# A windowed linear attention rebuilt from products of normed tokens with themselves, in a two-layer attention kernel

## The chip, the cores and the metric

The kernel runs on one core of a Trainium2 chip. The metric is device time in microseconds (us) of one execution; lower is better. A core has five engines that run their own instruction streams and meet only at semaphores: PE (matrix products, into PSUM), DVE (elementwise and reductions), ACT (elementwise functions with scale and bias), POOL (small elementwise work in SBUF) and SP, which issues the DMAs here.

## The reference, cut to what matters

`x` is 4 images of 128 channels x 64 x 64 pixels, float32. Layer 0 is a group norm, full softmax attention over the 4096 pixels of each image, an output projection and a residual. Layer 1 takes the pixels as tokens and does two things, each with a residual: a linear (softmax-free) attention over windows, then a mixture of 8 experts of which 2 are taken for each token. The change concerns the linear attention only:

```python
def _L1_attn_ref(x, Wq, bq, Wk, bk, Wv, bv):       # x = layer norm of the tokens, 4 x 4096 x 128
    bs, w = 256, 256                                # blocks of 256 queries
    nb, halo = S // bs, w - 1
    W = bs + 2 * halo                               # window: the block and 255 tokens on either side
    q, k, v = x @ Wq.T + bq, x @ Wk.T + bk, x @ Wv.T + bv
    # k and v are padded with zeros at the ends of an image and cut into windows of W rows
    attn = einsum('bnqh,bnkh->bnqk', q_blk, k_win) / sqrt(D)
    return einsum('bnqk,bnkh->bnqh', attn, v_win)
t = t + _L1_attn_ref(_ln_t(t), ...)                 # _ln_t: layer norm over the 128 channels, no weights
```

Without a softmax, a block's output is its queries times one 128 x 128 matrix, the sum of k v^T over its window. That sum is made of per-block sums; a window takes all of its own block and all but one edge token of each neighbour.

## The kernel before, in words

The 4 images are cut into 32 chunks of 512 tokens (two blocks of 256). Time is cut into slots. Each chunk has 16 score slots: in one of them PE multiplies 128 queries with 1024 keys (six products of 512 columns, in three fp16 passes, line 1019), DVE takes the negative maximum (776), ACT exponentiates (514); five slots later ACT and DVE split the probabilities into a high and a low fp16 part (525, 786) and SP transposes them by DMA; from twelve slots later PE multiplies them with the values, twelve products of 256 columns in each slot (1037 to 1039). The scores alternate between two PSUM banks, so PE starts the scores of slot k when ACT has exponentiated those of slot k-2 (`bank_free`).

Everything behind layer 0's attention is "side work", spread over the slots by a table written out by hand, `STEPS`: a step has a lag in chunks and a slot j of 0 to 15, and each engine, having done its part of the main loop in that slot, runs the side steps that are due (`DUE`, `side`). The instructions of each engine keep this order. `CLOSER` replaces the table's entries for the last three chunks. When score slots have ended, the loop runs on for the remaining side steps: this is called the tail below.

The second attention is this part of the side work, for chunk m, with its slots in the table before:

- `turn0` to `back0` (lag 1, slots 1 to 6): PE transposes the 512 tokens into the one PSUM bank `ps0`, ACT sums and squares them (four pieces each), POOL makes reciprocal root and offset (`ln_rsqrt`), ACT scales (`ln_scale`) into `y`, PE transposes back (`turn_norm`) and ACT stores the normed tokens, channels first, in `y` (`ln_store`).
- `pair0`, `pair1` (slots 7, 8): PE multiplies each 128 tokens with the joined key and value weights (`l1_keys_values`, line 1065); DVE adds the biases and stores keys in `k3` and values in `v3` (797, 799).
- `queries` (slot 9): PE makes the queries (1058), ACT stores them with their bias (570), and POOL makes two copies of the values with one edge token set to zero (`mask_edges`, 409).
- `block0`, `block1` (slots 10, 11): PE multiplies the keys of a block with its values and the two masked copies (1075, 384 columns); DVE adds the three sums into a ring of window sums, `mst` (`add_windows`, 816 and 821).
- `sums` (lag 2, slot 12): ACT scales the two finished window sums into `mcur` (578).
- `attend` (lag 2, slot 13): PE multiplies them with the queries (1085); DVE adds the residual.

In the same slots PE runs eight pairs of gate spread and expert product (`spread0` to `expert7`, 1127 and 1131, slots 0 to 8), the router (slot 9), the query projection of the next chunk (slot 14) and more transposes. All of these share `ps0`, `ps1` and `ps2`.

In the first chunk `centre` multiplies expert and router weights with a centring matrix in three steps (slots 8, 10 and 12).

Of the kernel before, what the change touches and what calls it, by code (L numbers as in the profile page):

```python
# [5 lines left out]
def conv_attn_hybrid_kernel(nc, x, norm_w, norm_b, wq, bq, wk, bk, wv, bv_rows, wo, bo,  # L6
# [9 lines left out]
    P = 128  # L16
# [34 lines left out]
    with ctx:  # L51
# [6 lines left out]
        def sem(name):  # L58
# [62 lines left out]
        q1 = sb("q1", [P, 2, T])  # L121
        k3 = sb("k3", [P, 4, P])
        v3 = sb("v3", [P, 4, 3, P])
# [43 lines left out]
        l1_q_made, l1_q_stored, l1_kv_made, l1_kv_stored, edges_masked, block_summed, window_added = (  # L167
            sem(n) for n in ("l1_q_made", "l1_q_stored", "l1_kv_made", "l1_kv_stored", "edges_masked",
                             "block_summed", "window_added"))
        window_scaled, attended, t1_ready, logits_made, gate_step, exps_made = (  # L170
            sem(n) for n in ("window_scaled", "attended", "t1_ready", "logits_made", "gate_step", "exps_made"))
# [22 lines left out]
        def side_slot(n):  # L194
# [16 lines left out]
                 "pair0": (1, 7), "pair1": (1, 8), "queries": (1, 9), "block0": (1, 10), "block1": (1, 11),  # L211
                 "sums": (2, 12), "attend": (2, 13), "turn1": (2, 15), "sums1": (3, 0), "mean1": (3, 0), "squares1": (3, 3),
# [7 lines left out]
                  LAST - 1: {"sums": (2, 12), "attend": (2, 12), "turn1": (2, 13), "sums1": (2, 13), "mean1": (2, 13),  # L220
# [3 lines left out]
                  LAST: {"sums": (1, 13), "attend": (1, 14), "turn1": (2, 0), "sums1": (2, 0), "mean1": (2, 0),  # L224
# [125 lines left out]
        def _(pool):  # L350
# [31 lines left out]
            def ln_rsqrt(k, m):  # L382
# [19 lines left out]
                if k == 0:  # L402
                    pool.wait_ge(rsqrt_step[0], RSQRT_STEPS * (m + 1))
                    nc.gpsimd.tensor_tensor(noff[:, :], nmean[0][:, :], s[3], ALU.mult).then_inc(offset_made, 1)

            def mask_edges(m):
                pool.wait_ge(l1_kv_stored, 2 * m + 2)
                for s in (0, 1):
                    last = nc.gpsimd.tensor_tensor(v3[:, :, 2 * s, :], v3[:, :, 1, :],
                                                   edges[:, s, :].unsqueeze(2).to_broadcast([P, 4, P]), ALU.mult)  # L410
                last.then_inc(edges_masked, 1)
# [25 lines left out]
            def side(due):  # L437
# [6 lines left out]
                for m in due.get("queries", []):  # L444
                    mask_edges(m)
# [20 lines left out]
        def _(act):  # L466
# [89 lines left out]
            def ln_scale(m):  # L556
                act.wait_ge(offset_made, m + 1)
                for u in range(4):
                    part = slice(u * P, (u + 1) * P)
                    last = nc.scalar.activation(y[:, part], xt[0][:, part], ACT.Identity, scale=rsm[0][:, 3, u:u + 1],  # L560
                                                bias=noff[:, u:u + 1])
                last.then_inc(scaled, 1)

            def ln_store(m):
                act.wait_ge(norm_turned, m + 1)
                nc.scalar.activation(y[:, :], ps0[:, :], ACT.Copy).then_inc(normed, 1)

            def l1_query(m):
                act.wait_ge(l1_q_made, m + 1)
                nc.scalar.activation(q1[:, m % 2, :], ps0[:, :], ACT.Identity, bias=bq1_c).then_inc(l1_q_stored, 1)  # L570

            def scale_window(m):
                act.wait_ge(window_added, 2 * min(m + 2, NALL))
                if m == LAST:
                    act.wait_ge(attended, m)
                first = ring_slot(m, 1)
                if first + 1 < WR:
                    last = nc.scalar.activation(mcur[:, :, :], mst[:, first:first + 2, :], ACT.Copy, scale=float(C) ** -0.5)
                else:
                    for part in (0, 1):  # L580
                        last = nc.scalar.activation(mcur[:, part, :], mst[:, ring_slot(m, 1 + part), :], ACT.Copy,
                                                    scale=float(C) ** -0.5)
                last.then_inc(window_scaled, 1)
# [5 lines left out]
            def store_centred(i):  # L589
                act.wait_ge(centred, i + 1)  # L590
                dst = ew_s[:, 4 * i:4 * i + 4, :].rearrange("p a n -> p (a n)") if i < 2 else rw_s[:, :]
                nc.scalar.activation(dst, ps2[:, 0:dst.shape[1]], ACT.Copy).then_inc(centred_stored, 1)
# [7 lines left out]
            def side(due):  # L600
# [8 lines left out]
                for m in due.get("queries", []):  # L609
                    l1_query(m)  # L610
                for m in due.get("sums", []):
                    scale_window(m)
                for m in due.get("sums1", []):
                    ln_sums(1, m)
                for m in due.get("squares1", []):
                    ln_squares(1, m, waste)
                for m in due.get("logits", []):
# [30 lines left out]
        def _(dve):  # L648
# [145 lines left out]
            def l1_keys_values(m, i):  # L794
                dve.wait_ge(l1_kv_made, 2 * m + i + 1)
                kv = ps0[:, :].rearrange("p (a n) -> p a n", a=2)
                v.tensor_tensor(k3[:, 2 * i:2 * i + 2, :], kv[:, :, 0:P],
                                bkv1_s[:, 0:P].unsqueeze(1).to_broadcast([P, 2, P]), ALU.add)
                v.tensor_tensor(v3[:, 2 * i:2 * i + 2, 1, :], kv[:, :, P:2 * P],
                                bkv1_s[:, P:2 * P].unsqueeze(1).to_broadcast([P, 2, P]), ALU.add).then_inc(l1_kv_stored, 1)  # L800

            def add_windows(m, i):
                dve.wait_ge(block_summed, 2 * m + i + 1)
                if m >= 4:
                    dve.wait_ge(window_scaled, m - 3)
# [41 lines left out]
            def gate_compare(m):  # L847
                dve.wait_ge(l1_q_made, min(m + 3, NALL))
# [34 lines left out]
            def side(due):  # L883
# [5 lines left out]
                for m in due.get("pair0", []):  # L889
                    l1_keys_values(m, 0)  # L890
                for m in due.get("pair1", []):
                    l1_keys_values(m, 1)
# [23 lines left out]
            for slot in range(END):  # L916
# [20 lines left out]
                if slot in QUERY_LOW_AT:  # L937
                    query_low(QUERY_LOW_AT[slot])

        @block.tensor  # L940
        def _(pe):
# [108 lines left out]
            def turn_norm(m):  # L1050
                pe.wait_ge(scaled, m + 1)
                for u in range(4):
                    last = nc.tensor.transpose(ps0[:, u * P:(u + 1) * P], y[:, u * P:(u + 1) * P], ident[:, :])
                last.then_inc(norm_turned, 1)

            def l1_queries(m):
                pe.wait_ge(l1_kv_stored, 2 * m + 2)
                mm(ps0[:, :], wq1_s[:, :], y[:, :], start=True, stop=True).then_inc(l1_q_made, 1)  # L1058

            def l1_keys_values(m, i):  # L1060
                pe.wait_ge(normed, m + 1)
                if i:
                    pe.wait_ge(l1_kv_stored, 2 * m + 1)
                for u in range(2):
                    last = mm(ps0[:, 2 * u * P:2 * (u + 1) * P], y[:, (2 * i + u) * P:(2 * i + u + 1) * P],  # L1065
                              wkv1_s[:, :], start=True, stop=True)
                last.then_inc(l1_kv_made, 1)
# [11 lines left out]
            def l1_attend(m):  # L1079
# [3 lines left out]
                pe.wait_ge(l1_q_stored, m + 1)  # L1083
# [159 lines left out]
```

## Time and profile before

| | |
|---|---|
| median of 3 runs | 2098.42 us (2098.0 to 2098.76) |
| profiled execution | 2098.51 us, of which 2096.7 us is the span of the trace |
| PE busy | 2010.5 us (96%) |
| PE loading weights | 1281.0 us (61%) |
| DVE busy | 1780.3 us (85%) |
| ACT busy | 1592.8 us (76%) |
| POOL busy | 565.6 us (27%) |

Times in the rows below count from the span's start. A matmul's record is longer than the time until the next one starts, because PE's products overlap at their ends; the start of the next row is what tells how long PE was taken. Products of float32 operands show as two instructions each.

### The profile page before, as it was taken

The numbers are of one execution on the slowest core, as the hardware profiler recorded it, in microseconds if no ns is written. First come the engines' busy times: TensorE is split into PE (matmuls) and PEld (weight loads), VectorE is DVE, ScalarE is ACT, GpSimd is POOL, SyncE is SP. The second block draws the span as 40 slices with busy tenths as digits, with TensorE's granted clock in tenths as the row PEclk, the third lists the DMA queues.
The fourth block names the chain that finished last, engine by engine and source line by source line (L and its number), as shares of the span: only waits on it lengthen the run. The fifth ranks groups of instructions, "written<-read, shape, count | busy, mean of one in ns | idle before, by whom it ended". The sixth has DMA issues, their size and how long they took to land.

```text
span 2096.7 us, 34716 instructions
## 1 busy us (share of the span) xinstructions
PE 2010.5 (96%) x11903; PEld 1281.0 (61%) x11903; DVE 1780.3 (85%) x2948; ACT 1592.8 (76%) x3122; POOL 565.6 (27%) x1385
## 2 busy tenths in 40 slices
PE   4899999999999999999999999999999999999987
PEld 1555666665666666665666666666566666666653
DVE  4888899898898888998889989889888888888845
ACT  3888887778787788888678877778877778887831
POOL 0011222332223323332223232332223232333232
PEclk9999999999999999999999999999999999999999
DMA  2798988776787788887678888778668778877830
GB/s 70 141 181 163 159 161 154 149 144 126 137 158 148 149 156 151 160 157 137 120 139 160 156 156 153 147 150 148 131 125 149 144 150 149 151 153 150 156 71 16
DMA packets 1083171, 297.46 MB, mean 142 GB/s; under 512 B 1068157, under 2 KB 1070685, under 8 KB 1082997
## 3 DMA queue, kind: packets, MB, share of 16 engines
q1 hardware_dynamic: 1081268, 294.78, 75.5%
q8 instruction: 96, 1.57, 0.3%
q10 hardware_dynamic: 1728, 0.46, 0.1%
q14 instruction: 79, 0.64, 0.1%
HBM read 18.35 MB, written 8.39 MB: 13 GB/s over the span
## 4 chain that ended last, share of the span: by engine, by line
PE 71%; DVE 10%; ACT 9%; issue 5%; POOL 2%; DMA 1%; ACTq 0%; SPq 0%; POOLq 0%; DVEq 0%
PE psS L1019 23%; PE ps L1131 9%; PE psO L1037 8%; PE psO L1039 8%; PE psO L1038 8%; DVE probs L776 4%; ACT probs L514 4%; PE ps L1075 3%; PE ps L1065 3%; DVE split L786 2%; PE ps L1127 2%; ACT split L525 2%; PE ps L1058 1%; PE ps L996 1%; PE ps L1097 1%
## 5 line engine op out<-in xcount | busy, mean ns | idle before, releaser
L514 ACT ACTIVATE probs<-psS,nb,sc 128x1024 f32<-128x1024 f32 x512 | 614.3, 1200 | 241.2 <-DVE probs L776 240.5
L786 DVE SCALAR_TENSOR_TENSOR split<-probs,weight,split 128x1024 f16<-128x1024 f32 x512 | 676.2, 1321 | 92.1 <-ACT split L525 85.2
L776 DVE TENSOR_SCALAR_CACHE_REDUCE probs<-psS,nsc 128x1024 bf16<-128x1024 f32 x512 | 655.1, 1279 | 93.0 <-PE psS L1019 86.3
L525 ACT ACTIVATE split<-probs,weight 128x1024 f16<-128x1024 f32 x512 | 587.0, 1146 | 67.6 <-POOL weight L375 66.4
L1037 PE MATMUL psO<-turned_p,vh 128*128 128x256 f16 x2048 | 558.8, 273 | 0.3 <-ACT zg L532 0.2
L1039 PE MATMUL psO<-turned_p,vl 128*128 128x256 f16 x2048 | 558.7, 273 | 0.0
L1038 PE MATMUL psO<-turned_p,vh 128*128 128x256 f16 x2048 | 558.7, 273 | 0.0
L1019 PE MATMUL psS<-kh,qh 128*128 128x512 f16 x1024 | 305.5, 380 | 9.7 <-ACT probs L514 6.3
L366 POOL TENSOR_TENSOR prod<-rowsum,rescale 128x4 f32<-128x4 f32 x128 | 31.0, 242 | 1022.7 <-ACT probs L514 1022.7
L1019 PE MATMUL psS<-kh,ql 128*128 128x512 f16 x1024 | 305.5, 380 | 0.0
L1019 PE MATMUL psS<-kl,qh 128*128 128x512 f16 x1024 | 305.5, 380 | 0.0
L1131 PE MATMUL ps<-zg,ew_s 128*128 128x512 f32 x512 | 262.9, 596 | 0.0
L1038 PEld LDWEIGHTS psO<-turned_p,vh 128*128 128x128 f16 x2048 | 200.6, 98 | 85.7 <-issue 16.2
L1037 PEld LDWEIGHTS psO<-turned_p,vh 128*128 128x128 f16 x2048 | 201.0, 98 | 83.9 <-issue 12.4
L1039 PEld LDWEIGHTS psO<-turned_p,vl 128*128 128x128 f16 x2048 | 200.5, 98 | 23.4
L875 DVE TENSOR_TENSOR zg<-ps,t 128x512 f32<-128x512 f32 x248 | 168.8, 681 | 20.2 <-PE ps L1127 20.2
L1019 PEld LDWEIGHTS psS<-kh,qh 128*128 128x128 f16 x1024 | 97.9, 98 | 142.4 <-issue 93.6
L1019 PEld LDWEIGHTS psS<-kh,ql 128*128 128x128 f16 x1024 | 100.4, 98 | 121.5 <-issue 1.1
L1019 PEld LDWEIGHTS psS<-kl,qh 128*128 128x128 f16 x1024 | 100.3, 98 | 121.3 <-issue 0.8
L1127 PE MATMUL ps<-gT,sel 128*128 128x512 bf16 x256 | 98.0, 383 | 6.6 <-DVE zg L875 6.6
L1131 PEld LDWEIGHTS ps<-zg,ew_s 128*128 128x128 f32 x512 | 95.7, 192 | 11.2 <-DVE zg L875 2.3
L514 ACT ACTIVATION_READ_ACCUMULATOR probs<-psS,nb,sc 128x1 f32 x512 | 99.5, 194 | 0.0
(188 smaller groups left out, 2272.0 us busy)
## 6 DMA issues: line engine op xcount, KB each, us to landing
h<-x_in SPq DMA_DIRECT2D x32, 256.0 KB, 3.8
turned_p<-split SPq DMA_TRANSPOSE x512, 4.3
tt<-x_in SPq DMA_DIRECT2D x32, 256.0 KB, 3.8
out<-ob SPq DMA_DIRECT2D x32, 256.0 KB, 2.9
ew_s<-expert_w SPq DMA_DIRECT2D x1, 512.0 KB
wkv_s<-l_wkvT SPq DMA_DIRECT2D x1, 128.0 KB
bkv_s<-l_bkv_rows SPq DMA_DIRECT2D x1, 128.0 KB
turned_p<-c_sel SPq DMA_DIRECT2D x1, 96.0 KB
```

The lines of the kernel that those rows point to most:

```text
L514: nc.scalar.activation(probs[:, k % RP, :], bank("scores", k), ACT.Exp, scale=sc[:, :], bias=nb[:, t % 2, g:g + 1], accum_out=rowsum[:, t ...
L525: nc.scalar.activation(split[:, k % RH, 0, :], probs[:, k % RP, :], ACT.Copy, scale=weight[:, t % 2, g:g + 1]).then_inc(high_split, 1)
L776: v.tensor_scalar(probs[:, k % RP, 0:KG // 2].bitcast(bf16), bank("scores", k), nsc[:, :], None, ALU.mult, ALU.min, accum_out=nb[:, t % 2, ...
L786: v.scalar_tensor_tensor(split[:, k % RH, 1, :], probs[:, k % RP, :], weight[:, t % 2, g:g + 1], split[:, k % RH, 0, :], ALU.mult, ALU.sub ...
L875: v.tensor_tensor(zg[:, e % 2, :], ps2[:, :], t1_of(m), ALU.mult).then_inc(gated, 1)
L1019: last = mm(dst[:, half * T:(half + 1) * T], q[:, n % 2, query], key[:, at:at + T], start=first, stop=final)
L1037: mm(dst, vh[:, kt, :], high, start=(kt == 0), stop=False)
L1038: mm(dst, vh[:, kt, :], low, start=False, stop=False)
L1039: last = mm(dst, vl[:, kt, :], high, start=False, stop=(kt == KT - 1))
L1065: last = mm(ps0[:, 2 * u * P:2 * (u + 1) * P], y[:, (2 * i + u) * P:(2 * i + u + 1) * P], wkv1_s[:, :], start=True, stop=True)
L1127: mm(ps2[:, :], sel[:, e, :], gT[:, :], start=True, stop=True).then_inc(gate_spread, 1)
L1131: mm(ps1[:, :], ew_s[:, e, :], zg[:, e % 2, :], start=False, stop=(e == E - 1)).then_inc(expert_done, 1)
```

## The change

Write z for a normed token with the offset 1 added to each of its 128 entries. Keys and values are linear in z once the weights are centred and the biases are put along the mean: `ln_rsqrt` adds the 1 on POOL, and the prepared weights take the bias back out of it. Then the sum of k v^T is Wk (sum of z z^T) Wv^T, and the queries' weights can be joined with the keys'. So:

- `pair0`, `pair1` and `queries` are gone on all engines, with `k3`, `v3`, `q1` and their biases.
- `ln_scale` writes z, tokens first, to `z3[:, :, 1, :]`, and waits for the preceding chunk's block products; `ln_store` keeps z, channels first, in `z1`. `mask_edges` makes its two copies of z in slot 6, after `ln_scale`.
- `block0`, `block1` multiply z with z and its masked copies, the same shapes as before, in slots 8 and 9.
- `valued` (lag 2, slot 11): PE multiplies each of the two window sums, straight from the ring, with the values' weights (128 columns each); ACT stores the result in `mcur`.
- `mixed` (lag 2, slot 12): PE multiplies that with the joined query and key weights (256 columns); ACT stores it in `gcur`.
- `attend` (lag 2, slot 13) multiplies `gcur` with `z1`.
- `centre` gets two more steps (slots 14 and 16 of the first chunk) and DVE a step `fold_values`, which prepare the weights.

```diff
-        q1 = sb("q1", [P, 2, T])
-        k3 = sb("k3", [P, 4, P])
-        v3 = sb("v3", [P, 4, 3, P])
+        z1 = sb("z1", [P, 2, T])
+        z3 = sb("z3", [P, 4, 3, P])
+        bk1_c = sb("bk1_c", [P, 1])
+        gcur = sb("gcur", [P, 2, P])
...
-        CENTRE_AT = {first_slot(0) + 8 + 2 * i: i for i in range(3)}
+        CENTRE_AT = {first_slot(0) + 8 + 2 * i: i for i in range(5)}
...
-                 "pair0": (1, 7), "pair1": (1, 8), "queries": (1, 9), "block0": (1, 10), "block1": (1, 11),
-                 "sums": (2, 12), "attend": (2, 13), ...
+                 "edges": (1, 6), "block0": (1, 8), "block1": (1, 9), "valued": (2, 11), "mixed": (2, 12), "attend": (2, 13), ...
...
-                  LAST: {"sums": (1, 13), "attend": (1, 14), ...
+                  LAST: {"valued": (1, 14), "mixed": (1, 14), "attend": (1, 14), ...
...
                 if k == 0:
                     pool.wait_ge(rsqrt_step[0], RSQRT_STEPS * (m + 1))
-                    nc.gpsimd.tensor_tensor(noff[:, :], nmean[0][:, :], s[3], ALU.mult).then_inc(offset_made, 1)
+                    nc.gpsimd.tensor_tensor(noff[:, :], nmean[0][:, :], s[3], ALU.mult).then_inc(offset_step, 1)
+                    pool.wait_ge(offset_step, m + 1)
+                    nc.gpsimd.tensor_scalar(noff[:, :], noff[:, :], 1.0, None, ALU.add).then_inc(offset_made, 1)
             def mask_edges(m):
-                pool.wait_ge(l1_kv_stored, 2 * m + 2)
+                pool.wait_ge(scaled, m + 1)
...
-            def l1_query(m):
-                act.wait_ge(l1_q_made, m + 1)
-                nc.scalar.activation(q1[:, m % 2, :], ps0[:, :], ACT.Identity, bias=bq1_c).then_inc(l1_q_stored, 1)
-            def scale_window(m):
...
+            def store_valued(m):
+                act.wait_ge(valued, m + 1)
+                nc.scalar.activation(mcur[:, :, :].rearrange("p a n -> p (a n)"), ps0[:, 0:2 * P], ACT.Copy).then_inc(valued_stored, 1)
+            def store_mixed(m):
+                act.wait_ge(mixed, m + 1)
+                nc.scalar.activation(gcur[:, :, :].rearrange("p a n -> p (a n)"), ps0[:, 2 * P:4 * P], ACT.Copy).then_inc(mixed_stored, 1)
...
-            def l1_keys_values(m, i):
-                dve.wait_ge(l1_kv_made, 2 * m + i + 1)
...
+            def fold_values():
+                dve.wait_ge(centred_stored, 4)
+                v.scalar_tensor_tensor(wkv1_s[:, P:2 * P], bkv1_s[:, P:2 * P], 1.0 / C, ps2[:, 2 * P:3 * P], ALU.mult,
+                                       ALU.add).then_inc(values_folded, 1)
...
             def l1_block(m, i):
                 pe.wait_ge(edges_masked, m + 1)
-                pe.wait_ge(l1_q_stored, m + 1)
+                pe.wait_ge(normed, m + 1)
...
-                    last = mm(ps0[:, 0:3 * P], k3[:, 2 * i + u, :],
-                              v3[:, 2 * i + u, :, :].rearrange("p a n -> p (a n)"), start=(u == 0), stop=(u == 1))
+                    last = mm(ps0[:, 0:3 * P], z3[:, 2 * i + u, 1, :],
+                              z3[:, 2 * i + u, :, :].rearrange("p a n -> p (a n)"), start=(u == 0), stop=(u == 1))
...
+            def l1_values(m):
+                pe.wait_ge(values_folded, 1)
+                pe.wait_ge(window_added, 2 * min(m + 2, NALL))
+                if m:
+                    pe.wait_ge(summed[1], m)
+                for i in range(2):
+                    last = mm(ps0[:, i * P:(i + 1) * P], mst[:, ring_slot(m, 1 + i), :], wkv1_s[:, P:2 * P],
+                              start=True, stop=True)
+                last.then_inc(valued, 1)
+            def l1_mix(m):
+                pe.wait_ge(centred_stored, 5)
+                pe.wait_ge(valued_stored, m + 1)
+                mm(ps0[:, 2 * P:4 * P], wq1_s[:, :], mcur[:, :, :].rearrange("p a n -> p (a n)"),
+                   start=True, stop=True).then_inc(mixed, 1)
             def l1_attend(m):
-                pe.wait_ge(window_scaled, m + 1)
...
+                pe.wait_ge(mixed_stored, m + 1)
                 for i in range(2):
-                    last = mm(..., mcur[:, i, :], q1[:, m % 2, 2 * i * P:2 * (i + 1) * P],
+                    last = mm(..., gcur[:, i, :], z1[:, m % 2, 2 * i * P:2 * (i + 1) * P],
```

## Rows read from the trace of the kernel before

**Rows 1.** The page's busy time, share of the span and instructions of three engines.

```profile
PE 2010.5 (96%) x11903; PEld 1281.0 (61%) x11903; DVE 1780.3 (85%) x2948; ACT 1592.8 (76%) x3122; POOL 565.6 (27%) x1385
```

**Rows 2.** Stretches: length, busy of PE, PEld, DVE, ACT, POOL; clock; DMA share; GB/s.

```profile
128.00:192.00 64.00, 58.60 (x371) 37.84 (x370) 53.28 (x76) 52.95 (x95) 11.69 (x34) 0.97 0.91 172
640.00:704.00 64.00, 64.00 (x387) 41.32 (x386) 57.59 (x95) 51.46 (x102) 18.16 (x43) 1.00 0.80 154
204.00:208.00 4.00, 2.38 (x9) 1.25 (x10) 3.25 (x5) 4.00 (x9) 0.00 (x0) 0.76 0.69 131
```

**Rows 3.** PE's waits over the whole span: us in total, times, longest.

```profile
PE psS L1019 <- ACT probs L514: 6.3, 11, 1.0
...
PE ps L1085 <- ACT mcur L578: 2.2, 4, 1.2
```

**Rows 4.** PE in order of time: start, record's length, line, operation, tiles, shape, count.

```profile
708.81 1.03 PE L1065 MATMUL ps<-wkv_s,y 128*128 128x256 f32 x4
709.67 0.59 PE L1019 MATMUL psS<-kh,qh 128*128 128x512 f16 x2
...
713.09 1.10 PE L1058 MATMUL ps<-y,wq_s 128*128 128x512 f32 x2
714.03 0.59 PE L1019 MATMUL psS<-kh,qh 128*128 128x512 f16 x2
...
724.43 0.59 PE L1019 MATMUL psS<-kh,qh 128*128 128x512 f16 x2
...
727.04 1.03 PE L1085 MATMUL ps<-q,mcur 128*128 128x256 f32 x4
...
737.74 0.59 PE L1019 MATMUL psS<-kh,qh 128*128 128x512 f16 x2
...
1026.34 1.95 PE L1003 MATMUL psS<-wvo_s,h 128*128 128x128 f32 x16
```

**Rows 5.** Groups by line: count, busy us, mean ns, idle before and its releasers.

```profile
L1003 PEld LDWEIGHTS psS<-wvo_s,h 128*128 128x128 f32 x256 | 30.3, 192 | 14.8 <-ACT probs L514 13.9
...
L797 DVE TENSOR_TENSOR k<-ps,bkv_s 128x256 f32<-128x256 f32 x64 | 27.1, 423 | 14.6 <-PE ps L1065 14.5
L799 DVE TENSOR_TENSOR v<-ps,bkv_s 128x256 f32<-128x256 f32 x64 | 26.5, 414 | 0.0
...
L570 ACT ACTIVATE q<-ps,cols 128x512 f32<-128x512 f32 x32 | 21.9, 685 | 22.5 <-PE ps L1058 22.5
...
L578 ACT ACTIVATE mcur<-mst 128x256 f32<-128x256 f32 x24 | 9.7, 406 | 4.2 <-DVE mst L821 2.9 <-PE ps L1085 1.3
...
L404 POOL TENSOR_TENSOR noff<-nmean,rsm 128x4 f32<-128x4 f32 x32 | 6.4, 199 | 2.5
```

**Rows 6.** DVE in order of time, around the block sums of one chunk.

```profile
718.13 0.42 DVE L816 TENSOR_TENSOR mst<-ps,mst 128x256 f32<-128x256 f32 x1
718.47 0.28 DVE L821 COPY mst<-ps 128x128 f32<-128x128 f32 x1
...
719.45 1.28 DVE L776 TENSOR_SCALAR_CACHE_REDUCE probs<-psS,nsc 128x1024 bf16<-128x1024 f32 x1
```

**Rows 7.** ACT in order of time, in the same chunk.

```profile
721.16 1.19 ACT L514 ACTIVATE probs<-psS,nb,sc 128x1024 f32<-128x1024 f32 x1
...
725.85 0.40 ACT L578 ACTIVATE mcur<-mst 128x256 f32<-128x256 f32 x1
726.71 1.15 ACT L525 ACTIVATE split<-probs,weight 128x1024 f16<-128x1024 f32 x1 [0.46 <-POOL weight L375]
...
736.55 0.20 ACT L514 ACTIVATION_READ_ACCUMULATOR probs<-psS,nb,sc 128x1 f32 x1
```

**Rows 8.** The chain that ended last, in the tail: start, length, engine, tile, line.

```profile
2032.86 0.66 PE ps L1053 x4
...
2038.37 2.04 POOL v L409 x2
2040.46 1.57 PE ps L1075 x4
```

More of the change, by code:

```diff
@@ L210, in conv_attn_hybrid_kernel @@
         STEPS = {"residual": (1, 0), "turn0": (1, 1), "squares0": (1, 2), "norm0": (1, 3), "scale0": (1, 5), "back0": (1, 6),
[L211 to L212 removed]
+                 "edges": (1, 6), "block0": (1, 8), "block1": (1, 9), "valued": (2, 11), "mixed": (2, 12), "attend": (2, 13), "turn1": (2, 15), "sums1": (3, 0), "mean1": (3, 0), "squares1": (3, 3),
                  "norm1": (3, 5), "router": (3, 9), "logits": (3, 10), "compare": (3, 11), "weights": (3, 12),
@@ L219, in conv_attn_hybrid_kernel @@
         CLOSER = {LAST - 2: {"weights": (3, 13), "result": (4, 4), "store": (4, 5)},
-                  LAST - 1: {"sums": (2, 12), "attend": (2, 12), "turn1": (2, 13), "sums1": (2, 13), "mean1": (2, 13),
+                  LAST - 1: {"valued": (2, 10), "mixed": (2, 11), "attend": (2, 12), "turn1": (2, 13), "sums1": (2, 13), "mean1": (2, 13),
                              "squares1": (2, 14), "norm1": (2, 15), "router": (3, 0), "logits": (3, 1), "compare": (3, 1),
@@ L223, in conv_attn_hybrid_kernel @@
                              "result": (3, 13), "store": (3, 13)},
-                  LAST: {"sums": (1, 13), "attend": (1, 14), "turn1": (2, 0), "sums1": (2, 0), "mean1": (2, 0),
+                  LAST: {"valued": (1, 14), "mixed": (1, 14), "attend": (1, 14), "turn1": (2, 0), "sums1": (2, 0), "mean1": (2, 0),
                          "squares1": (2, 1), "norm1": (2, 3), "router": (2, 2), "logits": (2, 5), "compare": (2, 5),
@@ L443, in side @@
                     ln_rsqrt(0, m)
-                for m in due.get("queries", []):
+                for m in due.get("edges", []):
                     mask_edges(m)
@@ L565, in ln_store @@
                 act.wait_ge(norm_turned, m + 1)
-                nc.scalar.activation(y[:, :], ps0[:, :], ACT.Copy).then_inc(normed, 1)
-            def l1_query(m):
-                act.wait_ge(l1_q_made, m + 1)
-                nc.scalar.activation(q1[:, m % 2, :], ps0[:, :], ACT.Identity, bias=bq1_c).then_inc(l1_q_stored, 1)
-            def scale_window(m):
[L573 to L583, printed above, removed]
+                nc.scalar.activation(z1[:, m % 2, :], ps0[:, :], ACT.Copy).then_inc(normed, 1)
+            def store_valued(m):
[4 more added lines that the diff above has]
+                nc.scalar.activation(gcur[:, :, :].rearrange("p a n -> p (a n)"), ps0[:, 2 * P:4 * P], ACT.Copy).then_inc(mixed_stored, 1)
             def exp_logits(m):
@@ L616, in side @@
                     ln_squares(1, m, waste)
+                for m in due.get("valued", []):
+                    store_valued(m)
+                for m in due.get("mixed", []):
+                    store_mixed(m)
                 for m in due.get("logits", []):
@@ L938, in _ @@
                     query_low(QUERY_LOW_AT[slot])
+                if CENTRE_AT.get(slot) == 3:
+                    fold_values()
         @block.tensor
@@ L1160, in side @@
                     l1_block(m, 1)
+                for m in due.get("valued", []):
+                    l1_values(m)
+                for m in due.get("mixed", []):
+                    l1_mix(m)
                 for m in due.get("attend", []):
```

87 lines of the change are left out of this document (40 added, 47 removed).

## The prediction

> **What bounds the kernel now.** I read the busy shares first, then a table of stretches, then PE's own waits, then single chunks in order of time. The shares [rows 1] put PE first (96%), DVE behind it (85%), ACT third (76%). Averages don't decide, so the stretches come next [rows 2]: in 640 to 704 us, full steady state, PE is busy 64.00 of 64 us at a granted clock of 1.00, DVE 57.59, ACT 51.46. In 128 to 192 us, where the second attention of the first chunk starts and no expert runs yet, PE is busy only 58.60. PE's waits [rows 3] are small for a span of 2096.7 us: 6.3 us for ACT's exponentials at the scores, 2.2 us at the product with the queries. In the order of time [rows 4] a side product ends where the next scores start: a key and value pair starts at 708.81 and the next scores at 709.67, the queries at 713.09 and the next scores at 714.03, with no gap in between. So a microsecond of PE work taken out of a chunk should shorten the chunk by as much, until ACT or DVE is late.
>
> How late they may be is read at the scores: those at 737.74 [rows 4] need the bank that ACT's exponential frees at 736.55 + 0.20 = 736.75 [rows 7]. That is 0.99 us of slack, the smallest of the 16 score slots of this chunk.
>
> The Trainium skill, "Perfetto Trace Analysis", section "Identifying the Most-Contended Engine", says that matmul occupancy is a poor measure of headroom and wants the weight loads' busy share read instead. That share is 41.32 of 64 us here, which by this rule leaves PE room and makes another engine's chain the bound; the time that this would give is rival C. The starts that abut speak against it.
>
> **PE, per chunk.** Removed: two pairs of 0.86 us each and the queries, 714.03 - 713.09 = 0.94 us [rows 4]; together 2.66. The block products keep their shape and so does the last product, so they cost the same and only move from slots 10 and 11 to 8 and 9. Added: `valued`, two float32 products of 128 columns, four instructions. The nearest row has 16 such instructions in 1.95 us [rows 4], 0.12 each, so 0.49; if each had to wait for its own weight load of 192 ns [rows 5], 0.77. I take 0.49, since the same row has a different weight load for each product too. `mixed`, one product of 256 columns, is two instructions of the kind of which four take 0.86: 0.43. Net 0.92 - 2.66 = -1.74 us, over 32 chunks **-55.7 us** (-46.7 by the upper bound for `valued`).
>
> **DVE, ACT, POOL, per chunk.** DVE loses two instructions each of 0.423 and 0.414 us [rows 5], 1.67 us. ACT loses 0.685 and 0.406 and gets two stores of 256 columns out of PSUM, which no row shows; between the 0.41 of the 256-column copy and the 0.69 of the 512-column one [rows 5] I take 0.41, the same number of columns: -0.27 (at the other end +0.29). POOL gets one tiny instruction, 0.20 us [rows 5]. It lies ahead of ACT's scaling, and behind it on POOL's queue wait the weights for ACT's next split; PE's scores have more slack in those slots than at 737.74, so it costs nothing in the steady state. Where PE waits for the exponentials already, in the first three chunks of side work, it costs up to its 0.3 each. The edge copies, 2.04 us [rows 8], now start two slots before they are needed; in order behind them on POOL is only the next sum of the softmax, which waits for a later exponential. No DMA is added or moved.
>
> **The two new waits of PE.** Before, one ACT step stood between the window sums and their product. Now PE waits for ACT at `mixed` and again at `attend`, and everything PE has to do, the next scores first, is queued behind. When do both come? In the chunk shown, `attend` starts at 727.04 [rows 4]; with 1.74 us less ahead of it, 725.30. A slot's scores and values take PE 2.61 us (from the scores at 724.43 to `attend`), so `mixed` is reached at 725.30 - 2.61 - 0.43 = 722.26. ACT's store for it stands behind the exponential that started at 721.16 [rows 7]; that followed DVE's maximum at 719.45, which stood behind a block sum of 0.62 us, 718.13 to 718.75 [rows 6], that is now gone from this slot. So exponential 720.55 to 721.75, store to 722.15: 0.1 us before PE. The second store takes the place of the scaling that ended at 726.25 [rows 7]; both block sums are gone ahead of it, so 725.0, against 725.30. Both are in time by a few tenths at most, and a weight load of 0.19 may lie open. I take 0.15 us per chunk, over 28 chunks (32 without the first three and the last) **+4 us**; bounds 0 and 1.0 (28 us).
>
> The block sums now wait for PE in slots 8 and 9, where PE has an expert or the router ahead of the block product. DVE then waits, but the next maximum waits for scores that PE starts behind that same product, so nothing is later.
>
> What is late next: in slots 10 to 15 PE has less to do than DVE, and DVE has no gap there; DVE gains some 1.3 us by the moved sums against PE's 1.74. The slack of 0.99 falls to about 0.55. It holds.
>
> **Ends.** In the first three chunks of side work PE isn't full [rows 2], and I credit 1 us of the 1.74 each: **+2 us**. The two extra preparing steps and `fold_values` make DVE wait for ACT once in the first chunk: **+2 us** (0.5 to 4, one exponential and one split at most). In the tail nothing hides the chain: from the transposing back at 2032.86 to the block product at 2040.46 [rows 8] are 7.6 us, of which the edge copies' 2.04 must wait for the values. After the change these start beside the transposing, and PE has 2.6 us of its own in between, so the block product comes some 4.8 us earlier. One more store and product ahead of `attend`, with their hand-overs, give 1.9 back. That is -2.9 where the sum above has -1.74: **-1 us**.
>
> Sum: -55.7 + 4 + 2 + 2 - 1 = -48.7 us. Against the profiled execution's 2098.5 us (span 2096.7 and 1.8 around it) that is 2049.8; the median of the runs is 0.1 us lower, so **2050 us**.
>
> **Rivals.**
> A is this forecast: PE stays full in the steady state. 2040 to 2060.
> B: the hand-overs are late by most of a microsecond in each chunk. For it: 0.1 us of margin by my walk, and a chain DVE, ACT, PE, ACT, PE in three successive slots where PE has little else. Against: the older single hand-over cost 2.2 us in all [rows 3]. With 0.9 us instead of 0.15 in 28 chunks, 21 us more: 2071.
> C: PE is full only by its records, and ACT's chain sets the pace. Then the change is worth ACT's 0.27 us per chunk, 9 us: 2090. Against it: the slack of 0.99 us at the tightest place.
> D, slower: ACT's order, not its load, decides. Should a store come behind the following split and exponential (1.15 + 1.19 us [rows 7]) because PE's product reaches ACT after it has gone on, PE stands still for 2.5 us each chunk, more than the 1.74 saved: +0.8 us x 28, 2121. It decides from a wait of 1.74 us per chunk on. The order of ACT's steps makes each store wait for the product and not be passed over, so it needs PE late by a slot.
> E: PE's clock. Where PE was busy 2.38 of 4 us, the granted clock was 0.76, a stretch partly at 1.2 GHz [rows 2]; the steady state has 1.00. If waits at the two hand-overs brought one such fall into each chunk, half the time of a fall would be lost: about 1.7 us per chunk, all of the saving, 2098. The Trainium skill, "TensorE: Matmul & The Clock Gate", section "HAM oscillation — how this bites in real kernels", describes such a loop, in which each wait between bursts costs the clock again. The stretch of 128 to 192 us, with over 5 us without PE, still has 0.97, so waits of tenths should not do it.
>
> **Chances.** A 0.66, B 0.17, C 0.07, D 0.04, E 0.03; 0.03 for more than the sum (the tail's slow clock avoided, `valued` cheaper): 2036. Taking 2038 to 2073 holds A, nearly all of B, and leaves out C, D, E and the far ends. Faster by over 0.2% (4 us, about what can be told from no change here): A, B, C and the last, 0.93; within: E, 0.03; slower: D, 0.04.
>
> **What would show it.** Right: chunks shorter by 1.6 to 1.75 us, PE still busy nearly all of 64 us in a steady stretch; `valued` near 0.45 us from its start to the next scores, `mixed` 0.43; PE's waits at `mixed` and `attend` under 10 us in sum; the block product in the tail some 5 us earlier after the transposing. Wrong: PE's busy share in the steady state down by over a microsecond per chunk (B, C), a wait of more than 1.7 us at one of them (D), or a clock under 1.00 in the steady state (E).

## The result, and the profile after

The changed kernel takes 2073.6 us (median of 4 runs, 2073.0 to 2073.9) against 2098.5 us before: a ratio of 0.988, 95% interval 0.986 to 0.990. It is faster, as forecast, but by 25 us where 48.5 were forecast, and it lies just outside the range, which ended at 2073.

The page's busy shares after, to hold against [rows 1], and one steady stretch, to hold against the second of [rows 2]:

```profile
PE 1955.9 (94%) x11698; PEld 1247.7 (60%) x11785; DVE 1739.7 (84%) x2821; ACT 1578.1 (76%) x3118; POOL 591.6 (29%) x1417
```

```profile
631.00:695.00 64.00, 62.75 (x381) 40.28 (x384) 56.63 (x89) 52.36 (x104) 23.32 (x52) 1.00 0.83 156
```

PE, which was busy 64.00 of 64 us, now misses 1.25 in 64. The prediction named such a fall, by over a microsecond per chunk, as the sign of its being wrong. It points the right way but stays short of that mark: it is 0.95 us in a chunk (58.07 of 59.02 busy), and part of it is PE records that this trace lacks. A second trace of the changed kernel (`e12_changed_again` below), which has more of them, shows PE busy 63.48 of 64 us (633 to 697). Where on the time axis is the time lost? ACT copies a chunk's heads out of PSUM once per chunk; these copies mark the chunks. Before, the first, the fourth, two steady ones and the last:

```profile
127.71 0.77 ACT L532 ACTIVATE zg<-psO,cols,vsc 128x512 f32<-128x512 f32 x1
...
294.96 0.77 ACT L532 ACTIVATE zg<-psO,cols,vsc 128x512 f32<-128x512 f32 x1
...
674.73 0.78 ACT L532 ACTIVATE zg<-psO,cols,vsc 128x512 f32<-128x512 f32 x1
...
734.62 0.77 ACT L532 ACTIVATE zg<-psO,cols,vsc 128x512 f32<-128x512 f32 x1
...
2020.40 0.78 ACT L532 ACTIVATE zg<-psO,cols,vsc 128x512 f32<-128x512 f32 x1 [5.03 <-PE psO L1039]
```

After, the same five:

```profile
128.80 0.77 ACT L536 ACTIVATE zg<-psO,cols,vsc 128x512 f32<-128x512 f32 x1
...
292.84 0.77 ACT L536 ACTIVATE zg<-psO,cols,vsc 128x512 f32<-128x512 f32 x1
...
668.27 0.77 ACT L536 ACTIVATE zg<-psO,cols,vsc 128x512 f32<-128x512 f32 x1
...
727.29 0.77 ACT L536 ACTIVATE zg<-psO,cols,vsc 128x512 f32<-128x512 f32 x1
...
1994.83 0.78 ACT L536 ACTIVATE zg<-psO,cols,vsc 128x512 f32<-128x512 f32 x1 [4.42 <-PE psO L1042]
```

| stretch | before | after | change | forecast |
|---|---|---|---|---|
| to the first copy | 127.7 | 128.8 | +1.1 | +2 |
| first to fourth | 167.3 | 164.0 | -3.2 | -3 |
| fourth to last, 28 chunks | 1725.4 | 1702.0 | -23.4 | -44.5 |
| last to the end of the span | 76.3 | 77.2 | +0.9 | -3 |

The first two rows change from one execution to the next: in the second trace of the changed kernel the first to fourth copies take 166.9 us and not 164.0. The third row does not: it is 1701.9 there. So the -3.2 beside the forecast -3 is no confirmation, and the third row is what the experiments are read by.

A steady chunk went from 59.89 to 59.02 us, 0.87 in place of 1.59. PE's waits over the whole span say who is waited for; compare [rows 3]:

```profile
PE ps L1143 <- ACT gT L606: 18.9, 27, 1.3
...
PE ps L1147 <- DVE zg L880: 5.7, 18, 0.5
...
PE ps L1083 <- ACT mcur L576: 4.1, 5, 1.1
...
PE ps L1089 <- ACT gcur L580: 0.9, 2, 0.5
```

The two hand-overs that the prediction feared, at `mixed` (1083) and `attend` (1089), cost 5.0 us in all. None of their seven waits is in a steady chunk: three are where an image ends, four in the tail. The large loss is elsewhere: at slot 0 PE stands until ACT has stored the gates (`gT`), 27 times, and in slot 6 an expert product waits for DVE, 18 times. PE in order of time shows the new products at the forecast size, and the two waits:

```profile
693.30 1.02 PE L1147 MATMUL ps<-zg,ew_s 128*128 128x512 f32 x2 [0.30 <-DVE zg L880]
...
713.03 0.61 PE L1076 MATMUL ps<-wkv_s,mst 128*128 128x128 f32 x4
713.48 0.59 PE L1022 MATMUL psS<-kh,qh 128*128 128x512 f16 x2
...
716.08 0.60 PE L1083 MATMUL ps<-mcur,wq_s 128*128 128x256 f32 x2
716.51 0.59 PE L1022 MATMUL psS<-kh,qh 128*128 128x512 f16 x2
...
730.21 0.38 PE L1143 MATMUL ps<-gT,sel 128*128 128x512 bf16 x1 [0.60 <-ACT gT L606]
```

`valued` takes 0.45 us, `mixed` 0.43. The records of the bias product, which runs just ahead of line 1143 at slot 0, are missing in nearly all chunks of this trace. So its wait is shown at 1143, and the 18.9 us hold the bias product itself, 0.22 us each time. In the same way the spread product of slot 6 is missing, and the wait shown at 1147 holds it. The second trace has the bias product's records. There, and then before the change, the wait for the gates is:

```profile
PE ps L1137 <- ACT gT L606: 12.6, 27, 1.1
```

```profile
PE ps L1121 <- ACT gT L598: 4.3, 6, 1.1
```

**The wait at slot 0.** ACT around that place before, then PE before, then ACT after, and last ACT and PE in the second trace, where the bias product (1137) can be seen:

```profile
736.65 0.60 ACT L598 ACTIVATE gT<-ps 128x512 bf16<-128x512 bf16 x1
```

```profile
737.14 0.27 PE L1039 MATMUL psO<-turned_p,vl 128*128 128x256 f16 x1
737.30 0.39 PE L1121 MATMUL ps<-gT,eb_s 128*128 128x512 bf16 x1
```

```profile
729.33 0.60 ACT L606 ACTIVATE gT<-ps 128x512 bf16<-128x512 bf16 x1
```

```profile
672.61 0.60 ACT L606 ACTIVATE gT<-ps 128x512 bf16<-128x512 bf16 x1
```

```profile
672.62 0.27 PE L1042 MATMUL psO<-turned_p,vl 128*128 128x256 f16 x1
673.27 0.39 PE L1137 MATMUL ps<-gT,eb_s 128*128 128x512 bf16 x1 [0.37 <-ACT gT L606]
```

Before, the gates were stored at 737.25 and PE started the product that reads them at 737.30, just ahead of the scores whose slack of 0.99 us was looked at. Those 0.05 us are no margin. In the second trace after the change, where PE plainly waits, the product also starts 0.06 us behind the store (673.21, 673.27): that is the hand-over itself. Before, the bias product starts 0.16 us after the product ahead of it, and products that don't wait follow that one after 0.11 us (737.03 and 737.14 are two of them). So PE was held up there by 0.05 us already, in this chunk and, by 0.02 to 0.06, in most of the steady ones. After, the two starts lie 0.65 apart, a loss of 0.54 us.

From DVE's maximum of slot 10 (715.53 before, 709.32 after) to the end of that store are 21.72 us before and 20.61 after, 1.11 less. PE's own work from the scores of slot 10 to that product is 1.70 us less (two block products of 1.29 gone, 0.45 and 0.43 new). Of the difference of 0.59, 0.10 went into a short wait for the heads' copy in slot 15; the rest, some 0.5, is what the wait for the gates grew by.

Why DVE and ACT gained 1.1 and not the 1.3 forecast is seen at DVE's rank sum of slot 12, which waits for POOL's second tie instruction. After, POOL and then DVE:

```profile
717.23 1.62 POOL L422 TENSOR_TENSOR y<-y 128x256 f32<-128x256 f32 x1
```

```profile
716.99 1.28 DVE L794 SCALAR_TENSOR_TENSOR split<-probs,weight,split 128x1024 f16<-128x1024 f32 x1
718.19 0.16 DVE L800 RECIPROCAL inverse<-total 128x1 f32<-128x1 f32 x1
718.88 0.42 DVE L863 TENSOR_REDUCE rank<-y 128x32 f32<-128x256 f32 x1 [0.54 <-POOL y L422]
```

The same place before, POOL and then DVE:

```profile
724.42 0.72 POOL L418 TENSOR_TENSOR y<-y 128x256 f32<-128x256 f32 x1
```

```profile
724.54 1.69 DVE L786 SCALAR_TENSOR_TENSOR split<-probs,weight,split 128x1024 f16<-128x1024 f32 x1
```

POOL's addition and DVE's split, both between tiles in SBUF, hold each other up: whichever starts second takes longer, 1.69 in place of 1.28 for the split, 1.62 in place of 0.72 for the addition. In the 4 of the 32 chunks in which the two don't meet, both take their shorter time, before and after. The Trainium skill, "GPSIMD Engine Reference", section "Specifications", says that this engine shares its SBUF interfaces with VectorE and contends with instructions that have two SBUF inputs; the split has two, and the trace agrees. Before the change the addition started first in 28 chunks; after it the split does in 25.

**The wait in slot 6.** The chain of work in that stretch, after:

```profile
747.58 0.20 POOL noff L406
...
747.87 0.23 POOL noff L408
748.10 0.26 POOL weight L377
...
748.38 1.16 ACT split L529
...
749.60 1.17 issue
750.77 0.14 DVE bstats L731
...
751.37 0.69 DVE zg L880
```

POOL's added instruction (408) delays the softmax weights, these ACT's split, this DVE's split, statistics and gate product, and this PE's spread and expert product, which wait for the same gate product. In the order of POOL's queue 0.27 us stand there (747.83 is where `noff` 406 and its gap end, 748.10 where the weights start).

**The tail.** PE in order of time, after:

```profile
2007.54 0.65 PE L1056 MATMUL ps<-ident,z 128*128 128x128 f32 x4 [2.54 <-ACT z L566]
...
2011.06 2.07 PE L1065 MATMUL ps<-z 128*128 128x384 f32 x4
...
2017.48 0.67 PE L1083 MATMUL ps<-mcur,wq_s 128*128 128x256 f32 x2 [0.56 <-ACT mcur L576]
2018.62 1.62 PE L1089 MATMUL ps<-z,gcur 128*128 128x256 f32 x4 [0.47 <-ACT gcur L580]
...
2023.47 1.19 PE L1076 MATMUL ps<-wkv_s,mst 128*128 128x128 f32 x4 [1.32 <-ACT xt L546]
2025.72 1.19 PE L1083 MATMUL ps<-mcur,wq_s 128*128 128x256 f32 x2 [1.06 <-ACT mcur L576]
2027.38 2.07 PE L1089 MATMUL ps<-z,gcur 128*128 128x256 f32 x4 [0.47 <-ACT gcur L580]
2029.25 0.45 PE L1129 MATMUL ps<-identb,gparts 128*128 128x128 bf16 x4
```

From the transposing back to the block product are 3.5 us where [rows 8] had 7.6: 4.1 gained, 4.8 forecast. But from there to the transposing of an earlier chunk's gates (1129) are 18.2 us. Before it started at 2051.56 on PE, 11.1 us after the block product. In between PE now goes twice, for the last two chunks, through `valued`, `mixed` and `attend`, each waiting for ACT, and the gates stand behind the second. A part of it is PE's clock. Stretches of 12 us (columns as in [rows 2]), after and then before:

```profile
2018.00:2030.00 12.00, 7.58 (x23) 4.56 (x22) 2.34 (x7) 4.08 (x20) 5.21 (x15) 0.57 0.00 0
```

```profile
2048.00:2060.00 12.00, 9.89 (x30) 6.00 (x30) 4.72 (x13) 6.29 (x34) 5.21 (x16) 0.57 0.00 1
```

The granted clock falls to 0.57, mostly 1.2 GHz, in both tails. After the change that covers the second pass, whose `valued` and `mixed` have records of 1.19 us in place of 0.61 and 0.60; before, the fall came as the gates were transposed. From the last copy to the end the clock is 0.93 on average before and 0.91 after.

### The profile page after: what moved, and what is told of

It is laid out like the page before. It is cut to its first block, busy times and chain, and to the rows that moved or that the text cites. A ratio compares the mean times of both kernels' runs of the same rounds, so it can differ in the third digit from the quotient of the medians.

```text
span 2072.0 us, 34329 instructions
## 1 busy us (share of the span) xinstructions
PE 1955.9 (94%) x11698; PEld 1247.7 (60%) x11785; DVE 1739.7 (84%) x2821; ACT 1578.1 (76%) x3118; POOL 591.6 (29%) x1417
## 4 chain that ended last, share of the span: by engine, by line
PE 36%; ACT 23%; DVE 19%; issue 14%; POOL 8%; DMA 1%; ACTq 0%; POOLq 0%; another core or an unknown queue 0%; DVEq 0%
PE psS L1022 11%; ACT probs L518 8%; DVE probs L784 8%; ACT split L529 6%; PE ps L1147 6%; DVE split L794 5%; PE ps L1065 4%; PE psO L1040 3%; PE psO L1042 3%; PE psO L1041 3%; ACT xt L546 2%; POOL y L422 2%; ACT y L556 2%; POOL rsm L396 1%; POOL rsm L393 1%
## 5 line engine op out<-in xcount | busy, mean ns | idle before, releaser
L529 ACT ACTIVATE split<-probs,weight 128x1024 f16<-128x1024 f32 x512 | 587.3, 1147 | 78.9 <-POOL weight L377 77.2
L1040 PEld LDWEIGHTS psO<-turned_p,vh 128*128 128x128 f16 x2048 | 201.0, 98 | 91.7 <-issue 12.6
L1042 PEld LDWEIGHTS psO<-turned_p,vl 128*128 128x128 f16 x2048 | 200.6, 98 | 23.4
L1143 PE MATMUL ps<-gT,sel 128*128 128x512 bf16 x199 | 75.8, 381 | 27.0 <-ACT gT L606 18.9
```

The costliest lines, as they stand in the source:

```text
L529: nc.scalar.activation(split[:, k % RH, 0, :], probs[:, k % RP, :], ACT.Copy, scale=weight[:, t % 2, g:g + 1]).then_inc(high_split, 1)
L1040: mm(dst, vh[:, kt, :], high, start=(kt == 0), stop=False)
L1042: last = mm(dst, vl[:, kt, :], high, start=False, stop=(kt == KT - 1))
L1143: mm(ps2[:, :], sel[:, e, :], gT[:, :], start=True, stop=True).then_inc(gate_spread, 1)
```

## Experiments

All are timed beside the kernel before on the same chip (2098.7 to 2099.7 us there). The changed kernel is 2073.6 us in the first measurement, and 2076.2 in the last group (`e12_changed_again`); differences under 3 us in these times are not read. "Chunk" is the distance of the heads' copies in a steady chunk. "Fourth to last" is the time between those two copies in the profiled execution, 1725.4 us before. It is the finer measure: the two traces of the changed kernel differ by 0.1 us in it and by 2.3 us ahead of the fourth copy. Theory 1: PE is no longer the bound; DVE from slot 10 and then ACT set the pace, and PE waits at slot 0 for the gates and in slot 6 behind POOL's added step. The rival: PE is still the bound and the hand-overs at `mixed` and `attend` cost the rest (rival B of the prediction).

| kernel | us | ratio to before, interval | chunk | fourth to last |
|---|---|---|---|---|
| changed | 2073.6 | 0.988 (0.986 to 0.990) | 59.0 | 1702.0 |
| e1, `valued` twice | 2074.9 | 0.988 (0.986 to 0.989) | 59.0 | 1702.9 |
| e2, no added offset step | 2066.0 | 0.984 (0.983 to 0.986) | 58.8 | 1696.4 |
| e3, one tie step | 2060.4 | 0.982 (0.980 to 0.983) | 58.4 | 1687.8 |
| e4, no `mixed` | 2071.5 | 0.987 (0.985 to 0.988) | 59.0 | 1702.1 |
| e5, gates in slot 14 | 2075.9 | 0.989 (0.987 to 0.990) | 59.2 | 1705.4 |
| e6, offset behind the weights | 2063.8 | 0.983 (0.981 to 0.984) | 58.8 | 1695.1 |
| e7, rank over both halves | 2064.4 | 0.983 (0.982 to 0.985) | 58.6 | 1694.8 |
| e8, e6 and e7 | 2059.1 | 0.980 (0.979 to 0.982) | 58.4 | 1688.0 |
| e9, e8 and the query earlier | 2048.2 | 0.976 (0.974 to 0.978) | 58.1 | 1679.5 |
| e10, e9 and the last `mixed` later | 2046.9 | 0.976 (0.974 to 0.977) | 58.1 | 1679.5 |
| e11, before with e7's rank | 2097.8 | 1.000 (0.999 to 1.001) | 59.8 | 1724.7 |
| e12, changed, again | 2076.2 | 0.989 (0.988 to 0.991) | 59.0 | 1701.9 |

**e1, more work for PE**

```diff
-                for i in range(2):
+                for i in (0, 1, 0, 1):
                     last = mm(ps0[:, i * P:(i + 1) * P], mst[:, ring_slot(m, 1 + i), :], wkv1_s[:, P:2 * P],
```

> The changed kernel with the two products of `valued` in slot 11 done twice into the same place (0.45 us more of PE per chunk, result unchanged). Theory 1, from slot 10 on DVE and then ACT set the pace and PE stands at the start of slot 0 until ACT has stored the gates (0.6 us per chunk): the added work fits into that wait, 2073.6 plus 0 to 3 us, and the wait shrinks from 0.6 to about 0.15. Rival, PE is still the bound and what is missing lies in the hand-overs at `mixed` and `attend`: plus 0.45 x 32 = 14 us, 2088.

Measured 2074.9 us, the chunk unchanged, fourth to last 0.9 us longer. 0.45 us of PE work per chunk, 14 us in all, cost next to nothing: in this stretch PE is not the bound. PE's wait for the gates in it:

```profile
PE ps L1137 <- ACT gT L606: 5.3, 7, 1.1
```

With the bias product's records in both traces, 12.6 us in 27 places (e12) have become 5.3 in 7, near the 4.3 in 6 of the kernel before.

**e2, without POOL's added step**

```diff
-                    nc.gpsimd.tensor_tensor(noff[:, :], nmean[0][:, :], s[3], ALU.mult).then_inc(offset_step, 1)
-                    pool.wait_ge(offset_step, m + 1)
-                    nc.gpsimd.tensor_scalar(noff[:, :], noff[:, :], 1.0, None, ALU.add).then_inc(offset_made, 1)
+                    nc.gpsimd.tensor_tensor(noff[:, :], nmean[0][:, :], s[3], ALU.mult).then_inc(offset_made, 1)
```

> The changed kernel without POOL's instruction that adds 1 to the layer norm's offset (the second attention is then computed without its biases). Theory 1 with its second place: this 0.27 us stands ahead of the weights of ACT's next split, and through ACT and DVE ahead of PE's expert product of slot 6, which waits 0.3 us in most chunks: that wait goes, 5 to 8 us faster, 2066 to 2069. Rival, the step is hidden as the prediction said: 2073.6 within 1 us.

Measured 2066.0 us, 7.6 us less; a steady chunk is 0.25 us shorter (58.78 for 59.03), fourth to last 5.6. So the tiny instruction isn't hidden, and the prediction's "costs nothing in the steady state" is wrong.

**e3, without POOL's second tie step**

```diff
-                                        lower[...].to_broadcast([P, 4, E * E]), ALU.mult).then_inc(tie_step, 1)
-                pool.wait_ge(tie_step, m + 1)
-                nc.gpsimd.tensor_tensor(above[:, :, :], above[:, :, :], equal[:, :, :], ALU.add).then_inc(tied, 1)
+                                        lower[...].to_broadcast([P, 4, E * E]), ALU.mult).then_inc(tied, 1)
```

> The changed kernel without the second of POOL's two instructions that break ties between experts (equal logits are then not ranked). Theory 1: DVE's rank sum in slot 12 waits 0.54 us for it in the stretch that sets the pace, so the gates are stored about 0.5 us earlier and 0.5 x 27 = 13 us go, 2060. If only part of that stretch hangs on it: 2065. Rival, the hand-overs at `mixed` and `attend` hold PE: no change, 2073.6 within 1 us.

Measured 2060.4 us, 13.2 us less, and 14.2 from the fourth to the last copy: the wait for POOL in DVE's stretch becomes time, nearly one to one. PE now waits 4.6 us for the gates over the whole span, about what it did before the change (4.3).

**e4, one hand-over less**

```diff
-                for m in due.get("mixed", []):
-                    l1_mix(m)
...
-                pe.wait_ge(mixed_stored, m + 1)
+                pe.wait_ge(valued_stored, m + 1)
...
-                    last = mm(..., gcur[:, i, :], z1[...],
+                    last = mm(..., mcur[:, i, :], z1[...],
```

> The changed kernel without `mixed`: no product with the joined weights, no second store, the attention multiplies the window sums times values' weights directly (a wrong attention). PE loses 0.43 us per chunk, ACT 0.37, and one hand-over goes. Theory 1: PE only stands longer at slot 0; 0 to 5 us faster (tail and image boundaries), 2069 to 2073.6. Rival, PE and the hand-overs are the bound: 0.43 us and the hand-over's price in each of 32 chunks, 14 us for the work alone, over 20 with the wait, 2053 to 2060.

Measured 2071.5 us, 2.1 less, which isn't read; the chunk is unchanged at 59.0 and fourth to last at 1702.1. The rival's 14 to 20 us are not there. What PE no longer does it waits: its wait for the heads' copy, 0.4 us in 2 places after the change, is 12.4 us in 25 here. With e1 this settles the matter between the two theories.

**e5, the gates a slot earlier**

```diff
-                 "parts": (3, 13), "gates": (3, 15), "store_gates": (3, 15), ...
+                 "parts": (3, 13), "gates": (3, 14), "store_gates": (3, 14), ...
```

> The changed kernel with the gates' transposing and their store by ACT one slot earlier, in slot 14 of lag 3 in place of 15. Theory 1 says that PE's 0.6 us at the start of slot 0 is a wait for this one store, so it goes, and what remains is the work ACT does in another order: the exponential of slot 15 is later by the store's 0.5 us and PE's scores of slot 1 may wait 0.2 us for it. 0.4 x 27 = 11 us faster, 2063 (2058 to 2068). If instead ACT as a whole is behind, whatever it does first, no change: 2073.

Measured 2075.9 us: no gain, where 11 us were expected. The wait for the gates went, and another came in its place:

```profile
PE psO L1040 <- ACT zg L536: 11.6, 25, 0.7
```

Now PE waits for the heads' copy, which ACT makes half a microsecond later. ACT from slot 14 on is behind as a whole; the order in which it does things only chooses who waits.

**e6, the offset behind the weights; e7, the rank over both halves; e8, both**

```diff
-                 ... "norm0": (1, 3), "scale0": (1, 5), ...
+                 ... "norm0": (1, 3), "offset0": (1, 4), "scale0": (1, 5), ...
...
+            def ln_offset(m):
+                pool.wait_ge(rsqrt_step[0], RSQRT_STEPS * (m + 1))
...
-                                     above[:, :, :].rearrange("p a (e n) -> p (a e) n", e=E), AX.X, ALU.add))
+                                     y[:, :].rearrange("p (w k n) -> p k w n", w=2, n=E), AX.XY, ALU.add))
```

`ln_offset` (e6) holds the two instructions that make `noff`, taken out of `ln_rsqrt`. The last two lines are of e7, which also leaves out POOL's second tie instruction as e3 does.

> The changed kernel, result unchanged, with both of POOL's offset instructions moved from the end of the slot-3 chain to slot 4, where POOL first makes the softmax weights for ACT's split. Theory 1: the same 5 to 8 us as without the added step, 2066 to 2069. If the scaling by ACT, which waits for the offset, is now late instead: no gain or slower, 2073 to 2078.

> The changed kernel, result unchanged, without POOL's second tie instruction: DVE's rank sum runs over both halves instead (512 entries in place of 256, about 0.27 us longer). Theory 1: the wait of 0.54 us in DVE's stretch goes, 0.27 come back, so 0.27 x 27 = 7 us faster, 2066 (2063 to 2069).

> Both of these edits together, result unchanged. The two waits lie in different stretches of the chunk, at slot 0 and at slot 6, so the gains add: 7 + 7 = 14 us faster than the changed kernel, 2059 (2056 to 2063). If one stretch feeds the other, less than the sum: 2066.

Measured 2063.8, 2064.4 and 2059.1 us: 9.8, 9.2 and 14.5 less than the changed kernel. From the fourth to the last copy the gains are 6.9, 7.2 and 14.0: each as forecast, and they add up. In e8 PE is still late behind the gates in 26 places, 13.6 us by a trace that lacks the bias product's records as the first one does.

**e9, work taken out of ACT's stretch**

```diff
-    KEY_LEAD, QUERY_LEAD = 2, 6
+    KEY_LEAD, QUERY_LEAD = 2, 7
...
-        QUERY_LOW_AT = {slot + 1: n for slot, n in QUERY_AT.items()}
+        QUERY_LOW_AT = {slot + 2: n for slot, n in QUERY_AT.items()}
```

> The kernel of e8 with the next chunk's query projection on PE and its store on ACT one slot earlier (slot 13 in place of 14), DVE's part left where it is; result unchanged. In e8 PE still stands some 0.3 us at slot 0 for the gates' store. Theory 1: ACT is without a gap from slot 14 on and idle before it, so 0.57 us out of that stretch lets the gates be stored in time: a chunk of 58.15 us in place of 58.4, 0.27 x 27 = 7 us faster than e8, 2052 (2049 to 2055). If DVE's maximum of slot 15 holds it and not ACT: no change, 2059.

Measured 2048.2 us, 10.9 less than e8, and 8.6 less from the fourth to the last copy. A steady stretch of it, and its chunk by two heads' copies (58.10 us):

```profile
624.00:688.00 64.00, 64.00 (x392) 41.16 (x390) 58.24 (x90) 53.50 (x106) 21.06 (x51) 1.00 0.86 158
```

```profile
602.08 0.76 ACT L537 ACTIVATE zg<-psO,cols,vsc 128x512 f32<-128x512 f32 x1
660.18 0.77 ACT L537 ACTIVATE zg<-psO,cols,vsc 128x512 f32<-128x512 f32 x1
```

PE is full again, and the chunk is 1.79 us shorter than before, where the forecast's sum of PE work was 1.74. From the fourth to the last copy it is 46.0 us faster than before; the forecast for that stretch was 44.5.

**e10, the last chunk's mix behind the gates**

```diff
-                  LAST: {"valued": (1, 14), "mixed": (1, 14), "attend": (1, 14), ...
+                  LAST: {"valued": (1, 14), "mixed": (1, 15), "attend": (1, 15), ...
```

> The kernel of e9 with the last chunk's `mixed` and `attend` behind PE's transposing of the gates of two chunks before (one slot later in the table), result unchanged. The tail was forecast 1 us better than the chunk's average and came out 2.6 us worse. If the last chunk's two hand-overs hold up the gates there, 2 to 3 us faster than e9; if the tail is set elsewhere (PE's clock, the experts' chain), within 1 us.

Measured 2046.9 us, 1.3 less than e9, with runs from 2046.6 to 2048.0 against 2047.7 to 2050.4. That is too little to tell from none. In the two traces the stretch from the last copy to the end is 79.5 us (e9) and 77.0 (e10), 2.5 less as expected, but the granted clock in it also differs, 0.89 and 0.93. With one trace each, how much of the tail's loss lies in that order and how much in the clock stays open. It is the fastest version, 51.8 us under the kernel before.

**e11, the same edit without the change; e12, the changed kernel again**

> The kernel before with the rank sum of e7 alone, result unchanged. Theory 1: before the change PE had no wait at slot 0, so the same edit that gives 9 us after the change gives nothing here, 2098.4 within 2 us. If the edit is good by itself, it is also some 9 us faster here, 2089.

> The changed kernel again, on the chip of these runs, for comparison: 2073.6 within 2 us.

Measured 2097.8 us for e11, a ratio of 1.000 (0.999 to 1.001), and 2076.2 for e12. The edit that is worth 9 us after the change is worth nothing that can be told before it (0.7 us from the fourth to the last copy): there PE was held up at that place by a few hundredths of a microsecond only, so gates stored earlier had no more to give back.

## Why the prediction was wrong, step by step

- That PE was full before and sets the time: right, but for the few hundredths of a microsecond at slot 0. With the waits removed (e9) PE is full again and the chunk is shorter by what PE lost.
- PE's sum, -1.74 us per chunk: right to a few hundredths; `valued` 0.45 (0.49), `mixed` 0.43 (0.43).
- The two new waits at `mixed` and `attend`, +4 us: 5.0 us by the rows. That the two agree is luck: the forecast spread 0.15 us over 28 chunks, and the waits are in seven places, none of them in a steady chunk. Rival B had nearly the right time, 2071, by the wrong mechanism; e4 shows that it isn't the hand-overs. Rival C had the right kind of bound, a chain that ends in ACT, at the wrong price: it took ACT's 0.27 us less work per chunk, and the chain through DVE and ACT got shorter by 1.11.
- The step that failed: "The slack of 0.99 falls to about 0.55. It holds." It was read at the scores alone. PE waits for ACT at another instruction just ahead of those scores, the bias product that reads the stored gates, and there the margin was nothing. PE was given 1.70 us less to do up to that place, DVE and ACT got there 1.11 us sooner, and most of the rest is a wait: PE loses 0.54 us there in a steady chunk, where it lost 0.05 before.
- The forecast of 1.3 us for DVE's path took DVE's durations as they were. POOL's tie step, which had held up DVE's split by 0.4 us, now came second, took 0.9 us longer and held up the rank sum instead (e3).
- "It costs nothing in the steady state", of POOL's added instruction: wrong, 0.25 us in a steady chunk and 7.6 us in all by e2 (5.6 from the fourth to the last copy). The slack was again read at the scores, while the chain goes on from the weights to an expert product.
- Start and first three chunks: within 1 us of the forecast in the first trace and 3 us off in the second, so neither shown nor refuted. The tail: the block product came earlier as said, but the sum counted one chunk's added hand-over and not the second chunk's, nor the gates behind it: +0.9 in place of -3. The slower clock during the second pass has a part in it that no run separates.
- The clock (rival E) stayed at 1.00 in the steady state.

Of the 23.6 us missed, 21.1 lie between the fourth and the last copy and 3.8 in the tail, against 0.9 gained ahead of the first copy. Of the 21.1, some 12 are in the 18 steady chunks and 9 where one image follows another: there three chunks together took 200.2 us before and 198.3 after, 1.9 less where 4.8 were forecast. In the whole stretch e3 gives back 14.2 us, e2 5.6, and e9, with its three edits, 22.5. At each change of image e8 gives back 0.9 and e9 another 1.2; what holds up the rest there was not looked at.

## What to carry to other kernels

An engine that is busy all the time has a next bound somewhere under it. Before taking work off it, list the slack at every instruction of it that waits for another engine, not only at the one of the main loop; the smallest of them, plus what the other engine gains on the way there, is what the change can be worth (here nothing and 1.11 us; 0.87 came). An instruction that starts 0.05 us behind the one that released it has no slack: here that is the hand-over. A tiny instruction at the end of an in-order queue is priced by what stands behind it in that queue. And when only a part of a gain arrives, adding work to the engine in question (e1) tells in one run whether it still is the bound in that stretch.

## What was not expected of the hardware

POOL and DVE slowed each other by 0.9 and 0.4 us in one instruction (1.62 in place of 0.72 us, 1.69 in place of 1.28), and a shift of 0.36 us between the engines' streams changed which of them paid: POOL started 0.12 us ahead of DVE before and 0.24 behind it after.
